# First stage of an attention and feed-forward kernel with its units in another order

## The diff under test

The head of the program gets a fixed list of T, V and K units: four T, four K, four T, four K, four V, then pairs of T and V, four K, pairs again, four K and four V. Every engine walks through this list. The pieces of wk are used at the first four T, those of wv at the next four, the first strips of wq at the last four V, and sums begin at K unit 8. All loads of x move to SyncE's queue, between the pieces; the tables cos and sin are loaded in two parts. ScalarE begins with one Ln on a constant. The eviction semaphores of V and K units become one, and the banks follow the order of the list; those renamed waits are left out below.

```diff
-        for c in range(8):
-            put(("x", 0), "A", "wv", c)
-        for i in range(1, NT):
-            if 4 <= i < 12:
-                put(("x", i), "A", "wk", i - 4)
-            if i >= 6:
-                gamma(("x", i), "A")
-        for r in range(NU):
+        for kind, k in HEAD:
+            if kind == "T" and k < 4:
+                put(("T", k), "A", "wk", 2 * k)
+                put(("T", k), "A", "wk", 2 * k + 1)
+            if kind == "T" and 4 <= k < 8:
+                put(("T", k), "A", "wv", 2 * (k - 4))
+                put(("T", k), "A", "wv", 2 * (k - 4) + 1)
+            if kind == "V" and k >= 12:
+                put(("V", k), "A", "wq", 2 * (k - 12))
+                put(("V", k), "A", "wq", 2 * (k - 12) + 1)
+            if kind == "V" and k >= 8:
+                gamma(("V", k), "AD")
+            if kind == "K" and k >= 8:
+                gamma(("K", k), "AD" if k < 12 or k % 2 else "ADA")
+        for r in range(16, NU):
             strip = None
-            if 13 <= r < 17:
-                strip = r - 13
-            elif 29 <= r < 33:
+            if 29 <= r < 33:
...
+HEAD = [("T", k) for k in range(4)] + [("K", k) for k in range(4)]
+HEAD += [("T", k) for k in range(4, 8)] + [("K", k) for k in range(4, 8)]
+HEAD += [("V", k) for k in range(4)]
+for _k in range(4):
+    HEAD += [("T", 8 + _k), ("V", 4 + _k)]
+HEAD += [("K", k) for k in range(8, 12)]
+for _k in range(4):
+    HEAD += [("T", 12 + _k), ("V", 8 + _k)]
+HEAD += [("K", k) for k in range(12, 16)] + [("V", k) for k in range(12, 16)]
+
+PORD = {h: n for n, h in enumerate([h for h in HEAD if h[0] != "T"] + [("K", r) for r in range(16, NU)])}
...
+            def load_x(i):
+                after(sp, a_xn, i - 3)
+                sp.dma_start(out=xb[i % 4], in_=x0[128 * i:128 * i + 128, :]).then_inc(x_ld[i % 4], 16)
...
+            load_x(0)
             sp.dma_start(out=cst_t, in_=cst).then_inc(c_ld, 16)
-            load_pieces(("x", 0))
-            for i in range(1, NT):
-                if i == 8:
-                    sp.dma_start(out=cos_t, in_=cosd).then_inc(cs_ld, 16)
-                if i == 9:
-                    sp.dma_start(out=sin_t, in_=sind).then_inc(cs_ld, 16)
-                load_pieces(("x", i))
-            for r in range(NU):
+            for i in range(1, 4):
+                load_x(i)
+            load_pieces(("T", 0))
+            sp.dma_start(out=cos_t[:, 0:512], in_=cosd[:, 0:512]).then_inc(cs_ld, 16)
+            sp.dma_start(out=sin_t[:, 0:512], in_=sind[:, 0:512]).then_inc(cs_ld, 16)
+            for k in range(1, 4):
+                load_pieces(("T", k))
+            for i in range(4, 8):
+                load_x(i)
+            sp.dma_start(out=cos_t[:, 512:S], in_=cosd[:, 512:S]).then_inc(cs2_ld, 16)
+            sp.dma_start(out=sin_t[:, 512:S], in_=sind[:, 512:S]).then_inc(cs2_ld, 16)
+            for k in range(4, 8):
+                load_pieces(("T", k))
+            for i in range(8, NT):
+                load_x(i)
+            for h in HEAD:
+                if h[0] != "T":
+                    load_pieces(h)
+            for r in range(16, NU):
                 load_pieces(("u", r))
...
-            for i in range(NT):
-                after(pool, a_xn, i - 3)
-                pool.dma_start(out=xb[i % 4], in_=x0[128 * i:128 * i + 128, :]).then_inc(x_ld[i % 4], 16)
             pool.wait_ge(t_nd, 64)
...
+            def bank_taken(h):
+                after(pe, a_ev, PORD[h] - 1)
+                return bank(PORD[h] % 2)
+
             def v_unit(i):
                 pe.wait_ge(a_xnt, 2 * i + 2)
                 if i == 0:
                     pe.wait_ge(r_act, PC.cast[("wv", 7)])
-                after(pe, a_v, i - 1)
+                acc = bank_taken(("V", i))
...
-            t1(0)
-            for i in range(NT):
-                if i + 1 < NT:
-                    t1(i + 1)
-                v_unit(i)
...
+                bank_taken(("K", r))
...
+            for kind, k in HEAD:
+                if kind == "T":
+                    t1(k)
+                elif kind == "V":
+                    v_unit(k)
+                else:
+                    unit(k)
+            for r in range(16, NU):
+                unit(r)
...
-            act.wait_ge(setup, 1)
-            rstd1(0)
-            use_pieces(("x", 0))
-            for i in range(NT):
-                if i + 1 < NT:
-                    rstd1(i + 1)
-                evict1(i)
-                if i >= 1:
-                    copy_v(i - 1)
-                if i >= 1:
-                    use_pieces(("x", i))
-            copy_v(15)
...
+            act.wait_ge(setup, 1)
+            act.activation(col[:, 30:31], eps_ln, AF.Ln, bias=eps_ln)
+            for kind, k in HEAD:
+                if kind == "T":
+                    if k >= 8 or k % 4 == 0:
+                        rstd1(k)
+                    if k < 8 and k % 4 < 3:
+                        rstd1(k + 1)
+                    use_pieces(("T", k))
+                    evict1(k)
+                elif kind == "V":
+                    copy_v(k)
+                    use_pieces(("V", k))
+                else:
+                    copy_qb(k)
+                    if k >= 1:
+                        exp_r(k - 1)
+                    use_pieces(("K", k))
...
-            stat1(0)
-            for i in range(NT):
-                if i + 1 < NT:
-                    stat1(i + 1)
-                norm1(i)
-                use_pieces(("x", i))
...
+            for kind, k in HEAD:
+                if kind == "T":
+                    if k >= 8 or k % 4 == 0:
+                        stat1(k)
+                    if k < 8 and k % 4 < 3:
+                        stat1(k + 1)
+                    norm1(k)
+                else:
+                    if kind == "K":
+                        cos_sin(k)
+                        if k >= 1:
+                            clip(k - 1)
+                            elu1(k - 1)
+                    use_pieces((kind, k))
```

More of the change, by code:

```diff
@@ L285, in build_nc @@
         cs_ld = sem("cossin_ld")
+        cs2_ld = sem("cossin2_ld")
         r_ld = [sem(f"ring_ld{n}") for n in range(4)]
@@ L290, in build_nc @@
         a_xn, a_tr, a_xnt = sem("a_xn"), sem("a_tr"), sem("a_xnt")
-        a_pv, a_v = sem("a_pv"), sem("a_v")
-        a_p, a_qb, a_cs, a_rot = sem("a_p"), sem("a_qb"), sem("a_cs"), sem("a_rot")
+        a_p, a_ev, a_cs, a_rot = sem("a_p"), sem("a_ev"), sem("a_cs"), sem("a_rot")
         a_exp, a_min, a_fin = sem("a_exp"), sem("a_min"), sem("a_fin")
@@ L469, in v_unit @@
                     pe.wait_ge(r_act, PC.cast[("wv", 7)])
-                after(pe, a_v, i - 1)
+                acc = bank_taken(("V", i))
                 for d in range(16):
-                    mm = pe.matmul(bank(i % 2), xn_all[:, i // 4, d, 128 * (i % 4):128 * (i % 4) + 128],
+                    mm = pe.matmul(acc, xn_all[:, i // 4, d, 128 * (i % 4):128 * (i % 4) + 128],
                                    wvb[:, 512 * d:512 * d + 512], start=(d == 0), stop=(d == 15))
-                mm.then_inc(a_pv, 1)
-            t1(0)
-            for i in range(NT):
-                if i + 1 < NT:
-                    t1(i + 1)
-                v_unit(i)
+                mm.then_inc(a_p, 1)
             def unit_mms(r, d0, d1):
@@ L486, in unit_mms @@
                 for d in range(d0, d1):
-                    mm = pe.matmul(bank(r % 2), w[:, 128 * d:128 * d + 128], xn_all[:, tb, d],
+                    mm = pe.matmul(bank(PORD[("K", r)] % 2), w[:, 128 * d:128 * d + 128], xn_all[:, tb, d],
                                    start=(d == 0), stop=(d == 15))
@@ L541, in k_tokens, with unit @@
                 mm.then_inc(t_kt, 1)
-            for r in range(NU):
+            def unit(r):
                 sidx, tb = q_unit(r)
@@ L584, in _ @@
                 if n == 0:
-                    pe.wait_ge(a_qb, NU)
+                    pe.wait_ge(a_ev, PORD[("K", NU - 1)] + 1)
                     pe.wait_ge(t_ke, 16)
@@ L707, in use_pieces @@
                         if g < 3:
-                            act.wait_ge(a_p, 13 + 16 * g + h)
+                            act.wait_ge(a_p, PORD[("K", 12 + 16 * g + h)] + 1)
                         elif h < 2:
@@ L714, in use_pieces @@
                     else:
-                        act.wait_ge(a_p, 68 + 4 * (k // 8))
+                        act.wait_ge(a_p, PORD[("K", 67 + 4 * (k // 8))] + 1)
                         dst = wo_t[:, k // 2, 1024 * (k % 2):1024 * (k % 2) + 1024]
@@ L732, in copy_v @@
             def copy_v(i):
-                act.wait_ge(a_pv, i + 1)
-                act.copy(v_all[:, i], bank(i % 2)).then_inc(a_v, 1)
-            act.wait_ge(setup, 1)
-            rstd1(0)
-            use_pieces(("x", 0))
-            for i in range(NT):
-                if i + 1 < NT:
-                    rstd1(i + 1)
-                evict1(i)
-                if i >= 1:
-                    copy_v(i - 1)
-                if i >= 1:
```

(24 more changed lines are left out.)

## What the kernel has to compute

```python
def layer(x, Wq, Wk, Wv, Wo, w1, w2, w3):          # x: (8, 2048, 2048)
    h = layernorm(x)
    q, k, v = h @ Wq.T, h @ Wk.T, h @ Wv.T         # 16 heads; 4 heads of k and of v, 128 wide
    q, k = q * cos + rotate_half(q) * sin, k * cos + rotate_half(k) * sin
    qf, kf = elu(q) + 1, elu(k) + 1
    # causal linear attention: running sums of kf outer v and of kf, read by qf
    x = x + layernorm(attention(qf, kf, v) @ Wo.T)
    # quantize(w) = clip(round(w / (mean(|w|) + eps)), -1, 1), w1 and w2: (5632, 2048)
    h = layernorm(x)
    hid = sigmoid(h @ quantize(w1).T) * (h @ quantize(w2).T)
    return x + layernorm(hid @ quantize(w3).T)
```

## Where the time went without the edit

| | |
|---|---|
| time, median of 3 runs | 2629.3 us (2628.13 to 2630.32) |
| the profiled execution's time; its span | 2632.74 us; 2631.2 us |
| spans of the cores | 2617.9 to 2631.2 us |
| TensorE busy over the span | 2536.3 us, 96% |
| VectorE, ScalarE busy | 1046.9 us, 40%; 1188.8 us, 45% |
| the first transposes (T of tile 0), of tile 1 | start at 21.30, at 37.40 us |
| first V unit, first K unit | start at 39.06, at 128.00 us |
| rotary products of unit 16 end | at 207.17 us |
| one K unit to the next at full clock | 3.89 us |
| cast of a piece; eviction of a transposed tile, two halves (ScalarE) | 1.04; 1.91 us |
| sum of a piece on VectorE; on ScalarE | 1.22; 1.06 us |

### Its profile

The page is one execution under the profiler, slowest core; times in us unless marked ns, Lnnn a source line. Parts: engine busy times, 40 slices in busy tenths (PEclk is TensorE's granted clock), DMA queues, the critical chain, the costliest instruction groups (busy, mean ns, idle before and its releaser), DMA issues.

```text
span 2631.2 us, 33392 instructions; the slowest of 8 cores (2617.9 to 2631.2 us)
## 1 busy us (share of the span) xinstructions
PE 2536.3 (96%) x12180; PEld 1164.8 (44%) x12180; DVE 1046.9 (40%) x1387; ACT 1188.8 (45%) x1378; POOL 74.9 (3%) x115
## 2 busy tenths in 40 slices
PE   4799999989999999999999999999999999999998
PEld 2444444434444444444444444444444444444443
DVE  5467788656664434343333333333211111111111
ACT  4656777866544333333566566665430111111111
POOL 0000000000000000000000000000000000000000
PEclk9899999999999999999999999999999999999999
DMA  8799888677645666665445455454413212332320
GB/s 271 242 251 259 256 260 267 221 224 248 212 150 174 224 200 205 222 194 179 160 164 192 148 185 175 157 187 160 136 64 136 91 54 88 108 108 92 108 64 33
DMA packets 82128, 452.14 MB, mean 172 GB/s; under 512 B 9136, under 2 KB 9264, under 8 KB 48304
## 3 DMA queue, kind: packets, MB, share of 16 engines
q1 hardware_dynamic: 66240, 359.82, 43.4%
q0 software_dynamic: 15728, 90.18, 10.0%
HBM read 393.35 MB, written 56.62 MB: 171 GB/s over the span
## 4 chain that ended last, share of the span: by engine, by line
PE 87%; DMA 6%; ACT 3%; DVE 3%; issue 2%; ACTq 0%; SPq 0%; DVEq 0%; POOLq 0%; POOL 0%
PE psb L657 23%; PE psa L657 23%; PE psb L663 12%; PE psa L663 12%; PE psa L487 7%; PE psa L573 4%; DMA arena<-w1s 3%; PE psb L573 2%; PE psa L472 1%; DMA arena<-wv 1%; DMA arena<-w2s 1%; PE psb L452 1%; DVE arena L925 1%; DMA arena<-wqk 1%; PE psa L494 1%
## 5 line engine op out<-in xcount | busy, mean ns | idle before, releaser
L657 PE MATMUL psa<-arena 128*128 128x512 bf16 x2816 | 616.8, 380 | 0.0
L657 PE MATMUL psb<-arena 128*128 128x512 bf16 x2816 | 615.3, 379 | 0.0
L657 PEld LDWEIGHTS psa<-arena 128*128 128x128 bf16 x2816 | 276.1, 98 | 332.7 <-issue 2.0
L657 PEld LDWEIGHTS psb<-arena 128*128 128x128 bf16 x2816 | 275.3, 98 | 332.1
L832 ACT ACTIVATE arena<-arena 128x2048 bf16<-128x2048 f32 x132 | 263.6, 1997 | 283.6 <-DVE arena L1078 283.6
L1087 DVE TENSOR_TENSOR arena<-psb,arena 128x512 bf16<-128x512 f32 x176 | 121.1, 689 | 606.1 <-PE psb L657 603.6
L925 DVE BATCH_NORM_STATS2 arena<-arena 128x6 f32<-128x512 f32 x256 | 164.7, 681 | 492.9 <-ACT arena L882 472.8
L829 ACT ACTIVATE arena<-arena 128x2048 bf16<-128x2048 f32 (+1 forms) x132 | 263.7, 1998 | 128.5 <-PE psa L657 77.3
L487 PE MATMUL psa<-arena 128*128 128x512 bf16 x1280 | 310.8, 381 | 0.0
L663 PE MATMUL psb<-arena 128*128 128x512 fp8e4 x1408 | 305.2, 379 | 0.0
L663 PE MATMUL psa<-arena 128*128 128x512 fp8e4 x1408 | 305.2, 379 | 0.0
(11 more groups left out here) (98 smaller groups left out, 1616.2 us busy)
## 6 DMA issues: line engine op xcount, KB each, us to landing
arena<-w3s SPq DMA_DIRECT2D x88, 1024.0 KB, 6.7
arena<-w1s SPq DMA_DIRECT2D x88, 512.0 KB, 6.4
arena<-w2s SPq DMA_DIRECT2D x88, 512.0 KB, 5.9
arena<-w1s SPq DMA_DIRECT2D x44, 1024.0 KB, 6.5
arena<-w2s SPq DMA_DIRECT2D x44, 1024.0 KB, 6.9
arena<-x POOLq DMA_DIRECT2D x32, 1024.0 KB, 8.7
hids<-arena POOLq DMA_DIRECT2D x44, 512.0 KB, 6.9
arena<-wqk SPq DMA_DIRECT2D x40, 512.0 KB, 6.1
```

What stands on the lines that cost most here:

```text
L657: mm = pe.matmul(bank(4 * k + tb), qst[s % 3][:, 128 * d:128 * d + 128], q_all[:, d, 512 * tb:512 * tb + 512], start=(d == 0), stop=(d == 15))
```

## Measured

Change in run time: +2.4%.

The new kernel took 2692.8 us (2692.56 and 2693.1) against 2628.7 us before: a ratio of 1.0243 (95% interval 1.0225 to 1.026), so 64 us slower. It is slower, as forecast, but by twice the forecast size, and outside the range of 2645 to 2678 us.

The account below looks back on a forecast made before the run. Before unit 18 it took loads to bound the kernel at first and near 190 us, TensorE between. Lost look-ahead, waits and last units put unit 18 at 235, with the clock 240, against 207.6: some 30 us later, 2659 us, 2645 to 2678.

Parts of the forecast that it names:

- the chain: Tiles 8 on: rstd waits for the V unit's eviction; about 2.9 us each, 23 together, 1.2 more for four behind a sum.
- The slow clock: V units and transposes behind gaps: after a 2.2 us gap a pair took 1.9 us longer; 8 us added.
- the sum: Ends of units before unit 18: K unit 3 at 53 us, K unit 11 at 155, K unit 15 at 209.
- the last total: Start of unit 18: 235 us, with the clock 240, against 207.6 before.
- the tail: Last units before unit 18: four V units and two K units under 16 pieces of loads take 26 us.
- the forecast 240: Start of unit 18 with the slow clock included, in us, against 207.6 before.
- The other side: Stage before unit 18: loads alone set it, 46 MB end at 178 us, time 2610 us; faster 0.09.

## Review

### Why the prediction was right on the side and half as large as the truth

**The main cause: the new list takes away the look-ahead on the tiles of x.** A tile's rstd stands on ScalarE behind the eviction of the unit ahead of it, and TensorE needs the tile before its next unit, so eviction, rstd, normalisation and transpose run one after another with TensorE idle: 2.94 us at each of tiles 8 to 11, 9.00 at tile 12, 3.98 at each of tiles 13 to 15, and 9.61 at tile 4. With statistics, rstd and normalisation of tiles 8 to 15 issued one entry earlier and nothing else changed, the time fell from 2692.8 to 2661.4 us. With tiles 4 to 7 also one ahead, each behind one of the first K units, and the casts of wv moved behind these, it fell to 2649.7. The last K unit before the end of the stage, K unit 15, ended at 221.5, 191.7 and 179.1 us in these three, so the time follows it almost one to one. So 43 of the 64 us come back by runs, 31 of them by the look-ahead alone; how the other 12 divide between the look-ahead and the casts was not tested.

**That the chain would cost was right, almost to the link.** The forecast took 2.6 us from eviction to normalised tile, and about 2.9 with semaphores; it was 2.94. It put tile 4 at 9.5 us (9.61), tile 12 at 8 us (9.00 idle), a sum in the chain at 1.2 us (1.04), K unit 4 some 26 us after K unit 3 (25.0). It put the ends of K unit 3, K unit 7, V unit 3 and K unit 11 at 53, 97, 111 and 155 us; the trace has 55.9, 98.0, 112.0 and 160.6.

**The slow clock was a little undersized.** The forecast took 1.9 us for a transpose and V unit behind a gap; the rows that it read give 1.7 (1.72 and 4.66 against 1.06 and 3.62). It added 8 us for the clock in the sum but had only 5 in the last total. TensorE ran the T and V units behind these gaps at half clock for part of the time: summed over tiles 8 to 15, transposes took 3.8 us and V units 6.3 us more than the 1.05 and 3.62 they take at full clock. K unit 15 ended at 221.5 us instead of 209, or 214 with these 5.

**The step that failed is the tail, the last units before unit 18.** "Four V units and two K units under 16 pieces of loads take 26" took 46.2 us (221.5 to 267.7). The step counted the 16 pieces of the last four V units. In the trace ScalarE and VectorE worked on 22 pieces between 220.9 and 262.5 us, 1.9 us each: sums left over from K units 14 and 15, the 16, and one in unit 16's own place. ScalarE takes pieces and evictions in one order, so unit 16, whose matmuls ended at 250.3, was evicted at 262.5, and TensorE stood 11.06 us, in the midst of unit 17, before the rotary product of unit 16. This is 20 of the 28 us by which unit 18 came later than the forecast 240.

**What sets the tail.** Its pieces do, by runs, and the gaps do not. From the start of V unit 12 to the rotary product of unit 16 the median of the cores was 41.5 us with the gaps, 42.9 with the look-ahead for tiles 8 to 15 (cores 4 to 7), 42.2 with it from tile 4 on, and 40.3 with the gaps and the loads of x in a second queue. With six of the 22 pieces taken out of this place it was 30.8 to 31.8 us in the three kernels that did so, 1.7 to 1.9 us less for each. On their slowest cores the forecast's step then took about 33 to 34 us. So the six pieces that the sum left out are some 12 of its missing 20 us, and 26 was too little even for 16. The forecast treated the gaps and the loads as separate, and for the tail that holds. In the gaps the loads did fall, to 0.32 and 0.41 busy in the two stretches of T and V, and the stage's 51 MB came at 191 GB/s against 257 before. But that the bytes missed there made the tail longer is not shown.

**The other side was no danger.** The forecast's strongest way to a faster kernel, loads that alone set the stage and end at 178 us, needed the loads busy throughout; they were 0.62 busy.

**One queue did not cost; it saved 14 us.** All loads of x and of weights go through one queue in the new kernel. With only the loads of x put back in the second queue, the kernel took 2707.0 us. That gain was in the change, under a larger loss.

**What stays open.** With the look-ahead everywhere, the kernel is still 21 us above the one before (2649.7 against 2628.4). Its rows point to the loads at the end of the stage, 0.94 busy from 174 to 222 us with TensorE at 29.59 of 48. But leaving out six sums of weights there, which brought the rotary product of unit 16 forward by 9.6 us in the median of the cores, brought the output projection forward by only 4.0 and lowered the time by 3 us, which is within the spread of the executions. Moving eight sums to earlier units left it at 2652.8, with new waits of 5.0 and 9.8 us at V unit 2 and tile 8. So a shorter tail is not worth its own length in time, and what holds the rest was not shown. Nor was it shown whether the order of K before V can reach the kernel before at all.

### What to carry to other kernels

When a list of units is reordered, write for each engine the order in which it meets the steps of one unit, and look for a step that sits behind something which its own consumer must finish: a tile prepared one entry later than it was is a gap at every tile, however little work it is. Then ask what else stops in that gap: here the loads, 0.32 and 0.41 busy in the two stretches. At the end of a stage, count all pieces that stand ahead of an eviction on the engine that does both, those left over from the units before included: here 22 pieces of 1.9 us, not 16.

### What the runs showed of the hardware that had not been expected

- TensorE lost its clock to short gaps that repeat. With 9.00 us of idle time before tile 12 and 3.98 in each pair of 10.1 us behind it (tiles 13 to 15), the granted clock from 160 to 206 us was 0.78, a mix of the two levels of 1.2 and 2.4 GHz: all four V units took 4.42 to 4.70 us instead of 3.62, the transposes 1.68 to 1.87 instead of 1.05. Gaps of 2.94 us did both: at tiles 8 and 9 the V units took 4.46 and 5.30 us, at tiles 10 and 11 they took 3.62, with a granted clock of 1.00 from 130 to 145 us. With the gaps down to 0.42 us the V unit took 3.62. In "TensorE: Matmul & The Clock Gate", Part 1, the Trainium skill calls the lower clock the default state that activity releases; the first transposes of the kernel, at 1.86 us behind 17.39 us of idle time, agree.
- Two queues with the same bytes were worse than one in the right order: in the first 60 us the shares were 42.7% and 39.3%, and the first K unit, which waits for the casts of its weights, started 10 us later.
- A gain at the end of the first stage did not reach the end of the kernel in full: with six sums left out the rotary product of unit 16 came 9.6 us earlier in the median of the cores, the output projection 4.0, and the time fell by 3. Part of it came back as waits before later rotary products, 17.9 us instead of 10.6 on the slowest cores; the rest was not shown.
